# The last stage of a metaformer layer by groups of 512 tokens with the shared weights stationary, and the unused rows cleared from the weight loop

### What is the reference?

```python
hg = jnp.einsum('bsd,efd->bsef', x, shared_w_gate)          # 2 shared experts x 256
hu = jnp.einsum('bsd,efd->bsef', x, shared_w_up)
shared_out = jnp.einsum('bsef,edf->bsd', jax.nn.silu(hg) * hu, shared_w_down)
shared_out = shared_out / shared_w_gate.shape[0]
...
C = max(1, int(N * K * CAP_FACTOR / E))                     # 768 slots an expert
valid = slot < C                                            # a pair past its expert's slots adds nothing
...
hg = jnp.einsum('ecd,efd->ecf', expert_in, w_gate)
hu = jnp.einsum('ecd,efd->ecf', expert_in, w_up)
expert_out = jnp.einsum('ecf,edf->ecd', jax.nn.silu(hg) * hu, w_down)
sparse = jax.ops.segment_sum(fg[:, None] * expert_out.reshape(-1, D), dst, num_segments=N + 1)[:N]
return shared_out + sparse.reshape(B, S, D)
...
t = t + _L0_ffn_ref(_ln_t(t), ...)
```

### What was edited?

In the last stage TensorE takes groups of 512 tokens. The gate and up weights are now the stationary operand, 128 columns at a time, and 512 tokens the moving one, so that the hidden product comes out with the hidden channels on the partitions and goes to the down product without a transpose. The down product stays by tiles of 128 tokens, one group later. VectorE works out the rows of four tiles at once, adds the gathered rows to x1 two steps behind, and adds the shared result last. Tiles of tokens, gathered rows, x1 and outputs have eight or four buffers instead of two, the stage is written out without loops, and the output stores move from ScalarE's queue to the sync engine's.

In the expert stage the rows of blocks that don't run are cleared turn by turn (a turn is four blocks), one turn after each weight load, from the last turn down, and waited for once at the end. The rows of zeros that pairs without a slot point at become 128 rows of their own behind block 255, cleared first.

```diff
--- before.py
+++ after.py
@@ -969,6 +969,18 @@
 
                 for n, (to, src) in enumerate(shared):
                     sp.dma_start(to[:, :, :], src).then_inc(shared_in[n], 16)
+                last_turn = last_used(sp)
+
+                def clear(turn):
+
+                    with sp.If(turn > last_turn):
+                        sp.dma_start(rows_d[bass.ds(turn * (R * P), R * P), :].rearrange("(r p) n -> p r n", p=P),
+                                     zero[:, :].unsqueeze(1).to_broadcast([P, R, C])).then_inc(cleared, 16)
+                    with sp.Else():
+                        sp.sem_inc(cleared, 16)
+
+                sp.wait_ge(zero_set, 1)
+                sp.dma_start(rows_d[NB * P:NB * P + P, :], zero[:, :]).then_inc(cleared, 16)
                 with sp.Fori(1, E // W_SLOTS) as j:
                     for s in range(W_SLOTS):
 
@@ -978,17 +990,11 @@
                         sp.wait_ge(w_in, W_SLOTS * 16 * j + 16 * s)
                         settled(sp, passed)
                         sp.dma_start(w[:, s, :], experts[bass.ds(W_SLOTS * j + s, 1), :, :].rearrange("a p n -> (a p) n")).then_inc(w_in, 16)
-
-                sp.wait_ge(zero_set, 1)
-                last_turn = last_used(sp)
-                with sp.Fori(1, TURNS) as j:
-                    with sp.If(j > last_turn):
-                        sp.dma_start(rows_d[bass.ds(j * (R * P), R * P), :].rearrange("(r p) n -> p r n", p=P),
-                                     zero[:, :].unsqueeze(1).to_broadcast([P, R, C])).then_inc(cleared, 16)
-                    with sp.Else():
-                        sp.sem_inc(cleared, 16)
-                    sp.wait_ge(cleared, 16 * j)
-                    settled(sp, passed)
+                        clear(TURNS + W_SLOTS - 1 - s - W_SLOTS * j)
+                with sp.Fori(1, W_SLOTS) as j:
+                    clear(j)
+                sp.wait_ge(cleared, 16 * TURNS)
+                settled(sp, passed)
                 for n in range(len(shared)):
                     sp.wait_ge(shared_in[n], 16)
 
@@ -1174,220 +1180,189 @@
+    GROUPS, TILES = N // CH, CH // P
+    AHEAD = 2
+    TN = 8
...
+        x1, o = [[sb(f"{n}_{s}", [P, C]) for s in range(4)] for n in ("x1", "o")]
+        tn = [sb(f"tn_{s}", [P, C]) for s in range(TN)]
...
+        got = [[sb(f"got{s}{c}", [P, C]) for c in range(TOPK)] for s in range(4)]
+        place = [sb(f"place{s}", [P, TILES * TOPK], i32) for s in range(2)]
+        chosen = sb("chosen_", [P, TILES * TOPK, E])
+        row, fits = sb("row_", [P, TILES * TOPK]), sb("fits_", [P, TILES * TOPK])
+        spare_row = sb("spare_row", [P, 1])
+        tnT = [sb(f"tnT_{s}", [P, CC, CH]) for s in range(2)]
+        sg = [sb(f"sg_{s}", [P, CH]) for s in range(2)]
+        hT = [sb(f"hT_{s}", [P, SC, CH]) for s in range(2)]
+        ps_x, ps_g, ps_u, ps_y = [[ps(f"{n}_{s}") for s in range(2)] for n in ("ps_x_", "ps_g_", "ps_u_", "ps_y_")]
...
+                def load_normed(t):
+                    wait(sp, tn_turned, t - TN + 1)
+                    sp.dma_start(tn[t % TN][:, :], tn_v[t, :, :]).then_inc(tn_in[t % TN], 16)
+                def load_x1(t):
+                    wait(sp, gathered, t - 3)
+                    sp.dma_start(x1[t % 4][:, :], x1_v[t, :, :]).then_inc(x1_in[t % 4], 16)
+                for t in range(TN):
+                    load_normed(t)
+                for t in range(4):
+                    load_x1(t)
+                for t in range(TN, TN + 4):
+                    load_normed(t)
+                for t in range(NT):
+                    if t + 4 < NT:
+                        load_x1(t + 4)
+                    if t + TN + 4 < NT:
+                        load_normed(t + TN + 4)
+                    sp.wait_ge(done, t + 1)
+                    sp.dma_start(out_v[t, :, :], o[t % 4][:, :]).then_inc(stored[t % 4], 16)
+                for s in range(4):
+                    sp.wait_ge(stored[s], 16 * (NT // 4))
...
+                for t in range(NT):
+                    g, i = divmod(t, TILES)
+                    pool.wait_ge(placed, g + 1)
+                    wait(pool, gathered, t - 3)
+                    for c in range(TOPK):
+                        at = i * TOPK + c
+                        nc.gpsimd.indirect_dma_start(out=got[t % 4][c][:, :], out_offset=None, in_=rows_d,
+                                                     in_offset=bass.IndirectOffsetOnAxis(place[g % 2][:, at:at + 1], 0)).then_inc(rows_in[t % 4], 16)
...
+                def turn_tokens(t):
+                    pe.wait_ge(tn_in[t % TN], 16 * (t // TN + 1))
+                    wait(pe, tn_copied, t - 1)
...
+                        last = nc.tensor.transpose(ps_x[t % 2][:, at], tn[t % TN][:, at], ident)
...
+                def go_up(g, f):
+                    n = SC * g + f
+                    if f == 0:
+                        pe.wait_ge(tn_copied, TILES * (g + 1))
+                    wait(pe, silu_done, n - 1)
+                    for c in range(CC):
+                        last = nc.tensor.matmul(ps_g[n % 2][:, :], up[:, c, f * P:(f + 1) * P], tnT[g % 2][:, c, :], start=c == 0, stop=c == CC - 1)
+                    last.then_inc(gate_done, 1)
+                    wait(pe, h_done, n - 1)
+                    for c in range(CC):
+                        last = nc.tensor.matmul(ps_u[n % 2][:, :], up[:, c, SH + f * P:SH + (f + 1) * P], tnT[g % 2][:, c, :], start=c == 0, stop=c == CC - 1)
+                    last.then_inc(up_done, 1)
+                def go_down(t):
+                    g, i = divmod(t, TILES)
+                    pe.wait_ge(h_done, SC * (g + 1))
+                    wait(pe, done, t - 1)
+                    for f in range(SC):
+                        last = nc.tensor.matmul(ps_y[t % 2][:, :], hT[g % 2][:, f, i * P:(i + 1) * P], down[:, f, :], start=f == 0, stop=f == SC - 1)
...
+                for t in range(TILES):
+                    turn_tokens(t)
+                for g in range(GROUPS + 1):
+                    for f in range(SC):
+                        if g < GROUPS:
+                            go_up(g, f)
+                        if g + 1 < GROUPS:
+                            turn_tokens(TILES * (g + 1) + f)
+                        if g > 0:
+                            go_down(TILES * (g - 1) + f)
...
+                    wait(act, up_done, SC * (g - 1))
+                    nc.scalar.activation(tnT[g % 2][:, :, i * P:(i + 1) * P], ps_x[t % 2][:, :].rearrange("p (c t) -> p c t", t=P), ACT.Copy).then_inc(tn_copied, 1)
+                for t in range(TILES):
+                    copy_tokens(t)
+                for g in range(GROUPS):
+                    for f in range(SC):
+                        n = SC * g + f
+                        act.wait_ge(gate_done, n + 1)
+                        wait(act, h_done, n - 1)
+                        nc.scalar.activation(sg[n % 2][:, :], ps_g[n % 2][:, :], ACT.Silu).then_inc(silu_done, 1)
+                        if g + 1 < GROUPS:
+                            copy_tokens(TILES * (g + 1) + f)
...
+                def place_rows(g):
+                    at = slice(g * TILES * TOPK, (g + 1) * TILES * TOPK)
+                    if g >= 2:
+                        for t in range(TILES * (g - 2), TILES * (g - 1)):
+                            dve.wait_ge(rows_in[t % 4], 16 * TOPK * (t // 4 + 1))
+                    link(nc.vector.tensor_tensor(chosen[:, :, :], k_sb[:, K_IOTA:K_IOTA + E].unsqueeze(1).to_broadcast([P, TILES * TOPK, E]),
+                                                 experts_of[:, at].unsqueeze(2).to_broadcast([P, TILES * TOPK, E]), ALU.is_equal))
+                    link(nc.vector.tensor_tensor(chosen[:, :, :], chosen[:, :, :], starts[:, :].unsqueeze(1).to_broadcast([P, TILES * TOPK, E]), ALU.mult))
...
+                    link(nc.vector.tensor_scalar(fits[:, :], slots_of[:, at], float(CAP), None, ALU.is_lt))
+                    link(nc.vector.tensor_tensor(row[:, :], row[:, :], slots_of[:, at], ALU.add))
+                    link(nc.vector.scalar_tensor_tensor(row[:, :], row[:, :], spare_row[:, :], fits[:, :], ALU.subtract, ALU.mult))
+                    nc.vector.tensor_scalar(place[g % 2][:, :], row[:, :], spare_row[:, :], None, ALU.add).then_inc(placed, 1)
+                    dve.wait_ge(placed, g + 1)
+                def hidden(n):
+                    g, f = divmod(n, SC)
+                    dve.wait_ge(silu_done, n + 1)
+                    dve.wait_ge(up_done, n + 1)
+                    wait(dve, down_done, TILES * (g - 1))
+                    nc.vector.tensor_tensor(hT[g % 2][:, f, :], sg[n % 2][:, :], ps_u[n % 2][:, :], ALU.mult).then_inc(h_done, 1)
+                def add_rows(t):
+                    dve.wait_ge(x1_in[t % 4], 16 * (t // 4 + 1))
+                    dve.wait_ge(rows_in[t % 4], 16 * TOPK * (t // 4 + 1))
+                    wait(dve, stored[t % 4], 16 * (t // 4))
+                    so_far = x1[t % 4]
```

(123 more changed lines are left out.)

### Where does the old version spend its time?

The page is one execution under the profiler, slowest core; times in us unless marked ns, Lnnn a source line. Parts: engine busy times, 40 slices in busy tenths (PEclk is TensorE's granted clock), DMA queues, the critical chain, the costliest instruction groups (busy, mean ns, idle before and its releaser), DMA issues. The chain is left out here.

```text
span 2927.5 us, 37184 instructions
## 1 busy us (share of the span) xinstructions
PE 2499.7 (85%) x8875; PEld 1264.0 (43%) x8876; DVE 1610.3 (55%) x3033; ACT 815.6 (28%) x1838; POOL 1345.5 (46%) x1428
## 2 busy tenths in 40 slices
PE   6588578217899888965999999999999999799998
PEld 3244233104566555632444444444444444344443
DVE  5999989953676677672222222222222222167777
ACT  2333223005544444411222222222222222111111
POOL 3000000000244444376776777666776676345655
PEclk8889789568998999876999999999999999899999
DMA  4033041245333333115565454565456554656666
GB/s 141 18 86 86 0 97 33 61 109 165 129 114 86 105 112 115 61 48 202 182 228 181 149 174 152 196 224 183 140 167 214 189 181 162 233 175 212 212 207 187
DMA packets 178042, 418.50 MB, mean 143 GB/s; under 512 B 36899, under 2 KB 60707, under 8 KB 168228
## 3 DMA queue, kind: packets, MB, share of 16 engines
q1 hardware_dynamic: 92836, 244.75, 26.1%
q0 software_dynamic: 49408, 107.66, 12.5%
q10 hardware_dynamic: 35712, 65.03, 5.9%
HBM read 296.30 MB, written 121.01 MB: 143 GB/s over the span
## 5 line engine op out<-in xcount | busy, mean ns | idle before, releaser
L1003 POOL DMA_INDIRECT xg<-tn_d,quarter x864 | 817.4, 946 | 347.5 <-issue 257.8
L1036 PE MATMUL ps_u<-w,xT 128*128 x1728 | 784.7, 597 | 29.4 <-DVE xT L1142 29.2
L1147 DVE TENSOR_TENSOR h<-sg,ps_u 128x256 f32<-128x256 f32 x216 | 91.0, 421 | 804.8 <-ACT sg L1090 804.8
L1036 PEld LDWEIGHTS ps_u<-w,xT 128*128 128x128 f32 x1728 | 312.6, 191 | 346.7 <-issue 345.7
L231 PE MATMUL ps_q<-xn,wt 128*128 128x512 f32 x768 | 351.0, 619 | 119.3 <-DMA wt<-in_w_qkv 113.0
L342 DVE SCALAR_TENSOR_TENSOR acc<-raw,tp,acc 128x4096 f32<-128x4096 f32 x96 | 430.3, 4485 | 35.6 <-ACT acc L273 32.2
L1054 PE MATMUL ps_y<-w,hT 128*128 x864 | 406.1, 592 | 1.5 <-ACT hT L1085 1.5
L1218 POOL DMA_INDIRECT got<-rows_d,place x192 | 207.4, 1080 | 197.2 <-DVE place L1349 148.4
L850 POOL COPY q_tile<-q 128x512 f32<-128x512 f32 x32 | 18.3, 626 | 596.3 <-DMA q<-q_d 596.3
L231 PEld LDWEIGHTS ps_q<-xn,wt 128*128 128x128 f32 x768 | 153.1, 201 | 310.3 <-issue 188.5
L1142 DVE STREAM_TRANSPOSE xT<-xg 128x512 f32<-128x512 f32 x216 | 239.8, 1110 | 44.1 <-DMA xg<-tn_d,quarter 24.7
(11 more groups left out here) (177 smaller groups left out, 2835.8 us busy)
## 6 DMA issues: line engine op xcount, KB each, us to landing
w<-in_experts SPq DMA_DIRECT2D x64, 1536.0 KB
rows_d<-y ACTq DMA_DIRECT2D x216, 256.0 KB, 3.2
k<-k_d SPq DMA_DIRECT2D x8, 1792.0 KB, 12.1
v<-v_win SPq DMA_DIRECT2D x64, 220.0 KB
xg<-tn_d,quarter POOLq DMA_INDIRECT x864
v_win<-tmp SPq DMA_DIRECT2D x128, 88.0 KB
rows_d<-zero SPq DMA_DIRECT2D x10, 1024.0 KB, 4.3
xr<-in_x_tok SPq DMA_DIRECT2D x32, 256.0 KB, 2.7
```

The lines of the kernel that those rows point to most:

```text
L1003: nc.gpsimd.indirect_dma_start(out=xg[s][:, f, :], out_offset=None, in_=tn_d.rearrange("n (q c) -> (n q) c", q=QS), in_offset=bass.Indirec ...
L1036: last = nc.tensor.matmul(ps_u[s % 2][:, :], xT[s % 2][:, c * P:(c + 1) * P], w[:, bass.ds(slot, 1), c * 2 * F:(c + 1) * 2 * F].rearrange( ...
```

### How fast was the old version?

| what | us |
|---|---|
| median time of 3 runs | 2934.53 |
| the profiled execution's own time | 2929.36 |
| its span in the trace | 2927.5 |
| TensorE matmul busy in the span | 2499.7 (85%) |
| VectorE busy in the span | 1610.3 (55%) |
| GpSimd busy in the span | 1345.5 (46%) |
| TensorE's first and last work in the last stage, from the span's start | 2551.04 and 2914.34 |
| the clearing DMAs of rows_d: number, size, median from issue to landing | 10, 1024.0 KB, 4.3 us |
| the last clearing DMA issued at | 2543.4 |
| share of the DMA engines busy in the expert stage, 2000 to 2480 | 0.53 |
| one pass of VectorE over the six choices of a tile x 64 experts (L1342), mean | 0.56 |
| stores of y to rows_d: number, size, median from issue to landing | 216, 256.0 KB, 3.2 us |

### What did the forecast say?

The prediction took the last stage to be bound by TensorE, so only its work and the stage's two ends count. Terms of -14 - 5 - 3 + 2 = -20 us took 2934.5 to 2914.5 us, range 2907 to 2922.

### Faster or slower?

The edit saved 0.85% of the run time.

The changed kernel takes 2907.34 us, the median of 7 runs (2898.23 to 2919.16), against 2932.32 us for the kernel before (median of 7, 2923.69 to 2944.20). The ratio is 0.9915 with a 95% interval of 0.9889 to 0.9941: about 25 us, or 0.85%, faster. The spans of the two profiled executions are 2927.5 and 2903.6 us, 23.9 us apart.

The account below looks back on a forecast made before the run.

Parts of the forecast that it names:

- the transposes of the hidden product: Last stage, TensorE: removing this step of 0.44 us a tile saves 14 us for 32 tiles.
- Swapping the operands leaves the products as they were: Last stage: as many 512-column matmuls, still 3.43 us for four chunks, so nothing else of TensorE's work changes.
- Adding the gathered rows ahead of the last product shortens the end by 5 us: End of last stage: 13.2 us behind TensorE become about 4, less an estimated 4 of waiting; net gain 5 us.
- The estimate of the wait: End of last stage: VectorE's 4.69 us additions come slower than 3.43 us down products; TensorE waits an estimated 4 us.
- Moving the clears shortens the changeover between the stages by 3 us: Start of last stage: clears landing in 4.3 us hold the changeover against a store's 3.2; 3 us off.
- The clears cost nothing where they are now, since the DMA engines are about half busy: Expert stage: clears issued earlier, where the DMA engines are about half busy, add no time.
- The prediction's way to a slower kernel: Clears stall TensorE 2 to 3 us each, ten turns; VectorE holds it 1 us a step: about 2970 us, slower 0.04.
- Turning four tiles before the first product costs 2 us: Start of last stage: four tiles must be turned and copied before the first product, an estimated 2 us more.
- VectorE's arithmetic for four tiles at once stays hidden: Last stage: a group's row arithmetic, estimated 6 to 7 us, delays a product by less than the double buffers cover.

### Why was the prediction right, and the step of it that failed?

The forecast was 2914.5 us with a range of 2907 to 2922, 20 us faster; measured were 2907.34 us, 25 us faster, at the low edge of the range. The main cause of the outcome is the one that the prediction named first: TensorE sets the pace of the last stage, busy 100 us of 100 before and after, and the change takes one piece of work off it, the transposes of the hidden product. A tile's step went from 11.18 to 10.74 us, 14 us for 32 tiles. With as many transposes put back alone, the stage behind its first up product grew from 345.9 to 358.8 us and the kernel took 2922.89 us, 0.9959 of the kernel before where the changed kernel takes 0.9915. With the transposes, the later addition of the rows and the old place of the clears all put back, the kernel took 0.9992 of the time before, interval 0.9975 to 1.0009: the rest of the new form (weights stationary, groups of 512 tokens, more buffers, no loops, the stores on another queue) gives nothing that these runs can tell from zero.

- *Swapping the operands leaves the products as they were.* Right: four chunks step by 3.43 to 3.44 us whichever operand is stationary.
- *Adding the gathered rows ahead of the last product shortens the end by 5 us.* The mechanism was right and the size too small. Behind TensorE's last product 13.2 us became 3.3 (4 were forecast), and TensorE's waits for VectorE in the last group are 1.03 + 1.52 = 2.6 us where 4 were estimated; a wait of 0.7 us ahead of the old last down product went too. That makes 13.2 + 0.7 - 3.3 - 2.6 = 8 us. The estimate of the wait set 4.69 us of VectorE's additions for each of the last tiles against TensorE's 3.43, without a count of these tiles: VectorE starts the last group with two tiles of rows to add. With the rows added four steps behind instead of two, so that four tiles are left, the end came 6.9 us later, 6.3 of it behind TensorE's last product.
- *Moving the clears shortens the changeover between the stages by 3 us.* It gave 4.45: TensorE's idle time went from 10.28 to 5.83 us. With the clears alone put back it was 10.68, so it is the clears that held it.
- *The clears cost nothing where they are now, since the DMA engines are about half busy.* This step failed. The mean share of 0.53 is one of 480 us later in the stage; where the ten clears fall it was 0.60 already, and they raised it to 0.74 over 178 us, a clear took 11.8 us to land instead of 4.3, and TensorE lost 2.0 us there, 2.3 us over the stage on the mean of three kernels against three. About half of what the changeover gave went back. The prediction's way to a slower kernel, 2 to 3 us for each of the ten clears, was ten times too dear. The clears are issued by the sync engine and the gathers that bring TensorE's tokens by GpSimd. The Trainium skill's page "DMA: Bandwidth & Descriptors", section "Issuing engines are not separate DMA queues", says that transfers end up on the same 16 DMA engines and interleave, whichever engine issued them. The trace fits that only as far as the clears landed 7.5 us later beside the loads, and TensorE was idle in this stretch and, beyond what the kernel before shows, in no other. That a late gather held TensorE is not shown: between 1380 and 1550 VectorE waited for gathers 3.8 us in all against 2.7 before, and the trace names nothing that ended TensorE's own gaps. The cause of the 2 us stays open.
- *Turning four tiles before the first product costs 2 us.* Right in size. From the first transposes to the first product it is 5.15 us instead of 1.80; of the 3.35 us more, three tiles at 0.44 us were only moved there, and 2.03 us are new, 0.44 of them a wait for the third tile of tokens.
- *VectorE's arithmetic for four tiles at once stays hidden.* Right: its three passes took 1.75 us each, and no wait of TensorE for VectorE is left in the stage but the two at the end.

The terms of the trace give -14.1 - 8.0 - 4.45 + 2.03, the expert stage +2.65, the first product of the new stage 0.66 us shorter, a new wait of 0.7 us ahead of the second group (its tokens are turned just ahead of it, with no down product between), and 1.88 us less in the two first stages, where nothing was changed: -23.7 of the 23.9 us. Part of the distance between 20 and 25 us is the end, put 3 us too small, and the changeover, put 1.45 too small; the clears' cost, left out, works the other way. That these errors cancel in part is luck, and so is the scatter of stages that the change didn't touch.

Left open: what the move of the clears is worth in time by itself. By the traces it is 4 us at the changeover less 2.3 in the expert stage, under 2 us, and in the three kernels with the shorter changeover TensorE then waited another 0.2 to 1.0 us for its third tile of tokens. The intervals of the timed kernels are 5 us wide to either side, or more, so no time here shows it.

### What carries over to other kernels?

Where the trace has one engine busy 100 us of 100, an instruction group taken off it is worth its step in the timeline (0.44 us here, though its row says 0.60) times its count, and hardly anything else in the stage is worth touching but its two ends. At the end, look for work that doesn't need the last product and put it ahead, and count how many tiles of it are really left when the last group begins. A transfer moved to "idle" DMA time has to be judged by the DMA share in the stretch where it will land, beside the loads that it follows, and not by the mean of another stretch. Here the ten clears follow ten weight loads in a row; spreading them over the 60 loads of the loop wasn't tried.

### What did the hardware show that was not expected?

How long TensorE runs at the lower clock behind an idle stretch is not fixed by the stretch. Behind the gap of 6.7 to 7.0 us in the expert stage, the first product (3.6 us at the upper level, 2.4 GHz) took 4.90 us in the kernel before, 5.71 in the changed one, and 4.95, 6.41, 5.51 and 6.39 in the four with something put back; the work around the gap is the same in all. The granted clock was 0.50 when it began; from 2515 to 2517 it was 0.59 on the mean in the kernel before and still 0.50 in the changed one, and from 2517 to 2519 1.00 and 0.65. The Trainium skill, page "TensorE: Matmul & The Clock Gate", section "What's actually happening", calls the warm-up run-variable, and these six numbers agree. A difference of one or two microseconds between two single traces has to be cleared of this before anything is read from it.

With the clears put back, TensorE began the last stage at 2552.59 with transposes alone, and its first product came at 2556.82. The granted clock was 0.50 up to 2554, 0.60 on the mean of 2554 to 2556 and 1.00 from 2556 on, so it rose ahead of the first product. In the five other kernels it was still 0.50 when the first product began, behind up to 4.2 us of unbroken transposes, and it rose only during that product. The same page, section "Part 4: PE-mode transpose", says that the full clock doesn't engage for transposes. Five of the six traces agree; the one with the clears put back does not, and there the measurement decides. Why this one differs stays open.
